# Lead-in low parts read later, one projection half moved back, and the experts' transfers issued by GpSimd

**Profiler page.** The page is one execution under the profiler, slowest core; times in us unless marked ns, Lnnn a source line. Parts: engine busy times, 40 slices in busy tenths (PEclk is TensorE's granted clock), DMA queues, the critical chain, the costliest instruction groups (busy, mean ns, idle before and its releaser), DMA issues. The chain is left out here.

```text
span 1280.6 us, 17343 instructions
## 1 busy us (share of the span) xinstructions
PE 1217.0 (95%) x6120; PEld 756.6 (59%) x6120; DVE 744.6 (58%) x1367; ACT 537.2 (42%) x917; POOL 531.7 (42%) x352
## 2 busy tenths in 40 slices
PE   5997999999999999999978999999999999999896
PEld 3774555554555545554347888776566656567675
DVE  6748666666666666667846887752222322227786
ACT  3522555555555555556624545322222122222341
POOL 1133566666666666657720444550000000027670
PEclk9998999999999999999988999999999999999898
DMA  7625122223333232223043673429898788846540
GB/s 267 242 59 123 45 60 60 66 68 76 76 76 74 70 75 68 68 68 122 21 144 124 213 256 109 156 66 375 331 351 336 279 327 329 335 147 203 176 154 33
DMA packets 78173, 199.31 MB, mean 156 GB/s; under 512 B 22758, under 2 KB 31590, under 8 KB 73224
## 3 DMA queue, kind: packets, MB, share of 16 engines
q1 hardware_dynamic: 67080, 187.67, 44.3%
q0 software_dynamic: 11008, 10.54, 2.9%
HBM read 156.63 MB, written 41.16 MB: 154 GB/s over the span
## 5 line engine op out<-in xcount | busy, mean ns | idle before, releaser
L870 POOL TENSOR_TENSOR acc<-probs 128x1024 f32<-128x1024 f32 x126 | 298.5, 2388 | 187.8 <-PE ps_o L965 185.6
L1076 DVE TENSOR_REDUCE mx<-ps_s 128x1 f32<-128x512 f32 x495 | 308.0, 684 | 91.2 <-PE ps_s L915 89.8
L1052 ACT ACTIVATE probs<-ps_t 128x512 f32<-128x512 f32 x512 | 271.2, 599 | 152.0 <-PE ps_t L935 135.3
L935 PE MATMUL ps_t<-stack 98*128 98x512 f32 x512 | 207.9, 417 | 4.1 <-ACT probs L1052 3.0
L915 PE MATMUL ps_s<-stack 96*128 96x512 f32 x495 | 206.7, 430 | 4.4 <-DVE part L1067 2.7
L915 PEld LDWEIGHTS ps_s<-stack 96*128 96x128 f32 x495 | 92.0, 191 | 92.7 <-DVE mx L1076 53.4
L935 PEld LDWEIGHTS ps_t<-stack 98*128 98x128 f32 x512 | 96.9, 191 | 71.7 <-ACT probs L1052 41.7
L946 PE MATMUL ps_o<-probs,v_all 128*32 128x512 f32 x1024 | 136.4, 604 | 0.0
L1578 POOL MEMSET e_gu<- 128x4096 f32 x1 | 3.5, 3525 | 258.5 <-PE ps_b L1707 258.5
L2156 DVE TENSOR_TENSOR gu<-sil,ps_up 128x512 f32<-128x512 f32 x44 | 30.2, 685 | 128.4 <-PE ps_up L1669 105.4
L1565 POOL DMA_INDIRECT xe_d<-h,slot_i x64 | 71.9, 1124 | 60.3 <-DVE slot_i L2004 43.0
(11 more groups left out here) (269 smaller groups left out, 1989.0 us busy)
## 6 DMA issues: line engine op xcount, KB each, us to landing
e_gu<-in_wgu SPq DMA_DIRECT2D x16, 2816.0 KB, 10.0
ws_raw<-in_wsh SPq DMA_DIRECT2D x35, 768.0 KB, 7.3
stack<-part SPq DMA_DIRECT2D x176, 128.0 KB, 2.3
e_da<-in_wd_a SPq DMA_DIRECT2D x16, 1024.0 KB, 6.0
e_db<-in_wd_b SPq DMA_DIRECT2D x16, 384.0 KB, 7.4
x_sb<-in_x SPq DMA_DIRECT2D x16, 256.0 KB, 4.6
wm<-in_wmod SPq DMA_DIRECT2D x4, 1024.0 KB, 7.0
xe_d<-zero SPq DMA_DIRECT2D x16, 256.0 KB, 9.1
```

The source lines that it names most:

```text
L870: eng.tensor_tensor(acc[:, hd, :], old, new, ALU.add).then_inc(s_add[hd], 1)
L935: eng.matmul(ps_t[tile % BANKS][:], stack[u % SLOTS3][:, 2 + hd, kt * P:(kt + 1) * P], stack[u % SLOTS3][:, hd, cc * HALF:(cc + 1) * HALF] ...
L1052: eng.activation(probs[:, (QT * u + kt) % RING, hd, cc * HALF:(cc + 1) * HALF], ps_t[tile % BANKS][:], ACT.Exp, scale=SCALE).then_inc(s_ex, 1)
L1076: eng.tensor_reduce(mx[:, u % 2, at, cc:cc + 1], bank(("S", u, m)), AX.X, ALU.max)\
```

**Old kernel.**

| what | value |
|---|---|
| median of 3 runs (lowest, highest) | 1284.13 us (1281.62, 1286.16) |
| the profiled execution: its time, its span | 1282.69 us, 1280.6 us |
| busy: PE, DVE, ACT, POOL | 1217.0, 744.6, 537.2, 531.7 us |
| 92 to 150 us: PE busy, granted clock | 51.33 us of 58, 0.91 |
| the first transposed score product of pair 0 starts at | 118.53 us |
| 840 to 1020 us (experts): PE busy, DMA share | 176.94 us of 180, 0.80 |
| 1185 to 1200 us (gathering): PE busy | 9.44 us of 15 |
| issue to landing, a 128 KB move into the stack, by SyncE and by GpSimd | 2.3 and 4.6 us |
| issue to landing, gate and up weights of two experts, 2816 KB, by SyncE | 10.0 us |

**Task.**

```python
x = L0_attn_query                                       # (2, 1024, 512)
h = _layernorm(x) * (1 + ca) + sa
x = x + ga * attn(h, Wqkv, Wproj, bproj)                # softmax(q k^T / sqrt(32)) v, 16 heads
h = _layernorm(x) * (1 + cb) + sb
probs = softmax(h @ Wr); topw, topi = top_k(probs, 4)
shared = silu(h @ Wsg) * (h @ Wsu) @ Wsd * sigmoid(h @ Wse)
xe = zeros(E, CAP, H).at[sel, posc].add(h[tok] * valid)
ye = einsum(silu(einsum(xe, Wg)) * einsum(xe, Wu), Wd)  # per expert
x = x + gb * (shared + ye[sel, posc] * w)
```

**Change tried.** It has three parts. In the lead-in VectorE takes a low part four maxima later than TensorE computes the projection (`LEAD_READ`); pair 2's first half is computed two tiles later, and its second half after the sixth score tile of pair 1. In the prologue the memset of two rows of the first stack comes ahead of the first `rsqrt` of GpSimd. In the last stage the experts' loads (tokens, gate and up, down) and stores are issued by GpSimd, in the same order among themselves, ahead of the two memsets and the gathers; only the first gate and up load stays with SyncE and has a semaphore of its own.

```diff
             eng.memset(mhalf[:], -0.5).then_inc(s_id, 1)
             eng.wait_ge(s_id, 3)
+            eng.memset(stack0[3 * HN:3 * HN + 2, 2:4].bitcast(F32), 1.0).then_inc(s_id, 1)
+            eng.wait_ge(s_id, 4)
...
             rsqrt(0)
             rsqrt(1)
-            eng.wait_ge(s_rstd, 2)
-            eng.memset(stack0[3 * HN:3 * HN + 2, 2:4].bitcast(F32), 1.0).then_inc(s_id, 1)
-            eng.wait_ge(s_id, 4)
             rsqrt(2)
...
-    LEAD_P = {4: ("P", 1, 0), 11: ("P", 1, 1), 22: ("P", 2, 0), 28: ("P", 2, 1)}
+    LEAD_P = {4: ("P", 1, 0), 11: ("P", 1, 1), 24: ("P", 2, 0)}
+    LEAD_READ = 4
+    issued = []
     lead = []
     for m in range(TILES):
+        issued.append(("S", 0, m))
+        if m in LEAD_P:
+            issued.append(LEAD_P[m])
         lead.append(("S", 0, m))
-        if m in LEAD_P:
-            lead.append(LEAD_P[m])
-    tail = [("S", 1, 0), ("S", 1, 1), ("M", 0, 0)] + [("S", 1, m) for m in range(2, AHEAD)]
+        if m - LEAD_READ in LEAD_P:
+            lead.append(LEAD_P[m - LEAD_READ])
+    tail = [("S", 1, 0), ("S", 1, 1), ("M", 0, 0)] + [("S", 1, m) for m in range(2, AHEAD)] + [("P", 2, 1)]
...
-    for n, what in enumerate(order[2:], 2):
-        b = (n - 2) % (2 * BANKS) if n - 2 < len(lead) else n % BANKS
+    for n, what in enumerate(issued + order[2 + len(issued):], 2):
+        b = (n - 2) % (2 * BANKS) if n - 2 < len(issued) else n % BANKS
         bank_no[what], freed[what] = b, last.get(b, 0)
-        last[b] = n + 1
+        last[b] = use[what] + 1
...
             for m in range(2, AHEAD):
                 score(1, m)
+            proj(2, 1)
...
                 maximum(0, m)
-                if m in LEAD_P:
-                    low_part(*LEAD_P[m][1:])
+                if m - LEAD_READ in LEAD_P:
+                    low_part(*LEAD_P[m - LEAD_READ][1:])
...
             for m in range(2, AHEAD):
                 maximum(1, m)
+            low_part(2, 1)
...
-                        load_gu(0)
+                        eng.dma_start(free[0], wgu[0]).then_inc(s_lgf, 16)
...
-                if g == TAIL + 4:
-                    wait_routed(eng)
-                    load_x(0)
-                    load_down(0)
-                    load_gu(1)
-                for e, stage in stages_at(g):
-                    if stage == 0 and e + 1 < E // 2:
-                        load_x(e + 1)
-                    if stage == 1 and e + 2 < E // 2:
-                        load_gu(e + 2)
-                    if stage == 3:
-                        if e + 1 < E // 2:
-                            load_down(e + 1)
-                        store_y(e)
...
+            wait_routed(eng)
+            load_x(0)
+            load_down(0)
+            load_gu(1)
+            for e in range(E // 2):
+                if e + 1 < E // 2:
+                    load_x(e + 1)
+                if e + 2 < E // 2:
+                    load_gu(e + 2)
+                if e + 1 < E // 2:
+                    load_down(e + 1)
+                store_y(e)
 
             eng.wait_ge(s_e1, E // 2 - 1)
             eng.memset(free[0][:, 0:2 * TOPK * D], 0.0).then_inc(s_zero, 1)
...
-                    eng.wait_ge(s_lgu[e % 2], 16 * (e // 2 + 1))
+                    if e == 0:
+                        eng.wait_ge(s_lgf, 16)
+                    else:
+                        eng.wait_ge(s_lgu[e % 2], 16 * (e // 2 + e % 2))
```

More of the change, by code:

```diff
@@ L1347, in finish @@
         s_lgu = [sem("expert_gate_up_loaded0"), sem("expert_gate_up_loaded1")]
+        s_lgf = sem("first_gate_up_loaded")
         s_ld = sem("expert_down_loaded")
@@ L1407, in load_shared @@
                 eng.dma_start(w_raw[:, i % 2], wsh[column(LOADS[i])]).then_inc(s_wl[i % 2], 16)
[L1409 to L1424, removed]
             def load_rest(t):
@@ L1566, in send, with load_x, load_gu, load_down @@
                                                bounds_check=SLOTS - 1, oob_is_err=False).then_inc(s_sc[q][r], 16)
+            def load_x(e):
+                ge(eng, s_e0, e)
+                eng.dma_start(e_x, xe_d[rows(e), :]).then_inc(s_lx, 16)
+            def load_gu(e):
+                ge(eng, s_e1, e - 1)
+                eng.dma_start(free[e % 2], wgu[e]).then_inc(s_lgu[e % 2], 16)
+            def load_down(e):
+                ge(eng, s_e3, e)
+                eng.dma_start(e_da[:].rearrange("p a b n -> p (a b n)"), wd_a[e]).then_inc(s_ld, 16)
+                eng.dma_start(e_db[:].rearrange("p a n -> p (a n)"), wd_b[e]).then_inc(s_ld, 16)
+            def store_y(e):
+                eng.wait_ge(s_ey, e + 1)
+                eng.dma_start(ye_d[rows(e), :], e_y).then_inc(s_yst, 16)
             eng.wait_ge(s_cst, 8)
```

**Effect.** Change in run time: -0.29%.

The kernel after takes 1280.41 us in the median of 20 runs (1276.66 to 1289.66), the kernel before 1284.15 us in 20 runs beside them (1281.37 to 1287.44). The ratio is 0.9971 with a 95% interval of 0.9958 to 0.9984: 3.7 us less. The profiled execution took 1279.54 us, with a span of 1277.5 us, 3.1 us under the span of before.

A forecast was written before the change was run, and what follows sets the result against it. TensorE was taken to bound most of the kernel, but VectorE the lead-in. Lead-in -4.5, memset 0, down weights -2.2 and gathers +1.5 us were summed to -5 us, giving 1279 us, range 1271 to 1289.

The forecast's parts named there:

- The down weights' term: Expert stage: TensorE's one 2.2 us wait for down weights SyncE issued late goes when GpSimd issues them: -2.2 us.
- The lead-in's forecast gain: Lead-in: VectorE's 6.1 us of waits for ScalarE nearly all go, 0.8 us left; with the moved half, about -4.5 us.
- The moved half: Before the first transposed product: pair 2's second half, about 2.8 us of TensorE, fills a 1 to 2 us wait; rest paid.
- The late gathers: Last stage: gathers start about 5 us later behind two memsets, partly hidden in TensorE's later stall: +1.5 us.
- The strongest way to a slower kernel: Expert steps: GpSimd's large loads double from 10.0 to 20 us, kernel about 1327 us; slower overall had chance 0.14.

**Why the time was right and its terms were not.**

**The number.** 1279 us had been forecast with a range of 1271 to 1289, as the sum of -4.5 us for the lead-in, -2.2 us for the late down weights and +1.5 us for the gathers. The measured change is -3.7 us. With the lead-in and the experts' part each timed alone it is made up of +0.7 us (-1.5 to +2.7) and -4.4 us (-6.3 to -2.3); the forecast for the experts' part was -0.7 us. The near agreement of the sums is luck: two errors, of 5.2 and 3.7 us by the medians, mostly cancel.

**Main cause.** The kernel is faster because the down weights of one expert step are no longer issued late. Before, SyncE issued all transfers in one order, and a store and reload of the residual stood ahead of these weights:

```profile
1022.12 1.79 SPq L1434 DMA_DIRECT2D res_d<-res  x4
1026.47 1.79 SPq L1442 DMA_DIRECT2D res<-x_d  x4
1028.31 0.43 SPq L1419 DMA_DIRECT2D e_da<-in_wd_a  x1
```

The down weights left at 1028.31 and 1028.78 us, the last of them landed at 1037.3 us, and TensorE waited 2.2 us. With all transfers left at SyncE and only this store and reload put behind the down weights, the kernel took 1276.99 us against 1283.48 (ratio 0.9952, 0.9935 to 0.9969). So the gain needs neither GpSimd nor a second queue; what frees the weights is that they no longer stand behind the other stream. The Trainium skill ("DMA: Bandwidth & Descriptors", section "Issuing engines are not separate DMA queues") says that transfers started by different engines run on the same 16 DMA engines, and that issuing from several only saves time on the sequencer. The runs agree. The time on SyncE that counted was not the 0.43 us in which it issues one down-weight transfer but the 6.2 us from 1022.12 to 1028.31 us: 3.6 us to issue the eight transfers of the residual and 2.6 us between its store and its reload.

**The down weights' term was mis-sized.** The forecast took the length of the wait, 2.2 us. The stretch from the instruction of ScalarE ahead of these down products to the one behind them was 6.7 us before and 2.7 us in all three traces in which the weights are not late (the whole change, the experts' part alone, the order alone), that is 4.0 us less. What goes beyond the wait is the clock: with the wait TensorE was granted 0.93 of the full clock from 1020 to 1045 us, without it 1.00, and the twelve down products behind the wait took 4.49 us, against 2.8 us one step earlier. But the trace of before is one execution. Four more traces keep the old order. With the half alone moved, and with pair 1's second half three tiles later, the wait was 3.0 and 2.7 us, the clock 0.93 and the stretch 7.5 and 7.0 us; with the lead-in's part alone, and with late reading alone, the wait was 1.6 and 1.5 us, the clock 1.00 and the stretch 4.4 and 4.3 us. So the late weights cost 1.5 to 4.8 us in an execution, 3.3 us in the mean of the five: the wait alone where the clock stayed full, and 1.6 to 1.8 us more where it fell. The median gain of 6.2 us (4.0 to 8.3) with the order alone mended lies above that mean; the traces don't show where the rest is from.

**The lead-in's forecast gain did not come.** The forecast said that four maxima between a projection and its low part cover the wait for ScalarE, and that VectorE gains what it had waited. The cover came: in the trace after, no low part among the maxima waited for ScalarE. The gain did not, because only VectorE had been priced. A projection holds one of the six PSUM banks, which TensorE fills in turn, until its low part is read, so reading it four maxima later takes TensorE's lead away: three times it stood still for 2.24 us or more, where before it had waited 0.25, 0.25, 1.64 and 0.81 us for low parts. When it restarts, VectorE has one tile left to read, and the next projection is not covered; VectorE then waits for TensorE, 1.92 us with TensorE at full clock and 3.42 us with most of the projection at half. Up to the last maximum of pair 0 VectorE waited 6.1 us before, 6.0 us after and 3.2 us with the lead-in's part alone; the forecast had left 0.8 us. With late reading alone, all four halves left in the lead-in, it waited 12.0 us, and the kernel took 1.0 us more than before (-0.8 to +2.7). That the bank is what holds TensorE is read from the releaser in the trace; no run had a seventh bank to take the cause away. Why VectorE's waits grew as far as 12.0 us in that run's trace is explained by the half clock only in part.

**The moved half was priced too low.** It was said to fill 1 to 2 us of TensorE's wait for the row of maxima, with 2.8 us of work. From the transposition of the maxima to the first transposed product it took 3.9 us before, 7.3 us after, 8.1 us with the lead-in's part alone and 7.7 us with the half alone moved. The filling was right, about 1 us. What failed is the size of the half: it ran for 4.4 us after, from 117.61 to 122.03 us, and for 5.2 and 4.8 us in the other two, as its matmuls started every 0.43 us through most or all of it instead of every 0.23. The Trainium skill ("TensorE: Matmul & The Clock Gate", section "Wait — 56ns, not 53.3ns?") gives start to start of a matmul of 512 columns as 426.7 ns at 1.2 GHz and 215.7 ns warm; the trace agrees at the lower clock with 0.42 to 0.43 us, and at the higher one it shows 0.23 us. The forecast had counted the half at full clock, though the timeline of TensorE before had steps of 0.43 us right behind the same wait:

```profile
119.09 0.63 PE L915 MATMUL ps_s<-stack 96*128 96x512 f32 x1
119.52 0.63 PE L935 MATMUL ps_t<-stack 98*128 98x512 f32 x1
119.95 0.63 PE L915 MATMUL ps_s<-stack 96*128 96x512 f32 x1
```

**The late gathers cost nothing in the end of the traces; the medians leave it open.** The forecast charged 1.5 us for memsets that now come behind the last store. The gathers started 5.8 us later against the work around them (3.35 us later on the clock, with the rest 2.4 us earlier), and they moved the path: the chain of work that ended last now goes from the last store through both memsets and the gathers (chain of waits, after: start, us):

```profile
1142.76 1.78 POOL e_gu L1583
...
1146.21 3.56 POOL e_gu L1585
...
1165.36 4.22 DMA e_gu<-ye_d,slots
...
1184.01 2.89 DMA res_d<-res
...
1187.29 0.74 SPq L1432
...
1189.02 4.30 DMA out<-part
...
1193.40 0.73 ACT part L1817
```

Before, it went through TensorE's products there:

```profile
1162.99 2.72 PE ps_acc L1683 x12
1165.71 2.72 PE ps_gate L1669 x12
```

From 1183 us on both chains go through SyncE's store and reload of the residual. ScalarE's rounding of the gated product came 2.4 us earlier than before at 1145 us, 0.4 us later at 1185 us, 1.0 us earlier at 1198 us and 2.5 us earlier at 1206 us. So 2.8 us were lost and came back in two steps. The first is TensorE's stall, which is there before and after. Waits of TensorE from 1150 us on, before:

```profile
PE ps_gate L1669 <- DVE ws_l L2011: 6.7, 4, 5.6
PE ps_acc L1683 <- DVE part L2046: 2.4, 1, 2.4
```

and after:

```profile
PE ps_acc L1688 <- DVE part L2054: 5.2, 1, 5.2
PE ps_gate L1674 <- DVE ws_l L2019: 3.5, 4, 2.3
```

9.1 us before and 8.7 us after, only in another place. The second is the clock: the twelve gate products behind the stall took 4.54 us before and 3.02 us after. In all six traces whose gathers are not late, TensorE's wait ahead of these products was 3.1 to 6.1 us and part of them ran at half clock; in the two with late gathers it was 2.1 and 2.3 us and none did. The medians do not settle the term. With only the experts' transfers moved to GpSimd, and so with late gathers, the kernel took 1278.47 us; with only the order mended, and without them, 1276.99 us; the difference is the forecast 1.5 us, but each median has an interval some 4 us wide.

**The strongest way to a slower kernel did not come.** It was that large loads double when GpSimd issues them, as small moves did (4.6 against 2.3 us). They landed in 10.5 us against 10.0. What GpSimd's issue added was 1.4 to 2.3 us on a 128 KB move (3.7 and 4.6 us in the two traces), 0.7 and 1.0 us on the two down-weight loads and 0.5 us on 2816 KB; it did not grow with the size.

**What is no effect of the change.** Between the last exponential (648 us) and 698 us the kernel after gained another 1.6 us on the one before. The run of the experts' part alone gained 2.1 us in the same stretch, and the one with the order mended 0.1 us, though all have the same code there. The granted clock from 650 to 700 us goes with it: the four traces that were granted 0.83 gained 1.6 to 2.1 us on the one before, and the three with 0.76 to 0.80 gained 0.1 to 0.6 us (0.80 before). So single traces differ by up to 2 us in this stretch, by where the low clock falls; that is why the parts are judged by their medians. The memset moved in the prologue wasn't timed alone. The 0.5 us by which the trace after is late ahead of the lead-in is no sign of it, as three traces with the old prologue are 0.5 to 0.7 us late there too.

**What to carry to other kernels.**

Before a wait is filled by reading a PSUM bank later, count the banks: here the reader's wait came back as the writer's, which then had no tiles ready when the next projection came. Where one queue issues the transfers of two streams, look in its timeline for the transfer that leaves late behind the other stream's wait; moving one of the two by a single place can win as much as giving a stream to another engine. And time the parts of a change one by one, even when the total is as forecast: here the total hid a part for which no gain was measured (+0.7 us, -1.5 to +2.7).

**What the runs showed that I had not expected.**

- What a stall of TensorE costs is not its length. The wait for the down weights cost just itself in two traces (1.5 and 1.6 us, clock 1.00 over 25 us) and 1.6 to 1.8 us more than itself in three (2.2 to 3.0 us, clock 0.93).
- The same instructions in the same order covered the lead-in 2.1 us slower in one trace than in another: the first exponential came 3.4 us later than before in the whole change and 0.9 us later with the lead-in's part alone, and 0.4 us of the difference was there ahead of the lead-in. What differs between the two is where the half clock falls.
- Direct transfers issued by GpSimd cost it 0.52 to 0.60 us each, however large, in the expert stage (2816 KB: 0.54 us).
